# Two negating reductions in place of a max and a scaled copy: the row maxima of a causal attention layer on eight cores

**Trace summary.** One profiled execution on the slowest core, in us unless ns is written; L12 is line 12 of the kernel. 1 busy time (PEld: TensorE's weight loads), 2 busy tenths in 40 slices (PEclk: granted clock), 3 DMA queues, 4 the chain that ended last, 5 costly groups with the idle time before them and its releaser, 6 DMA issues.

```text
span 214.9 us, 3855 instructions; the slowest of 8 cores (213.4 to 214.9 us)
## 1 busy us (share of the span) xinstructions
PE 185.6 (86%) x1478; PEld 132.2 (62%) x1478; DVE 155.4 (72%) x361; ACT 96.9 (45%) x174; POOL 102.9 (48%) x125
## 2 busy tenths in 40 slices
PE   8997999249994998968999999999999895999970
PEld 8875988137763886735544555455555575888850
DVE  0355999999895679559899898989732629836284
ACT  3558058404543023235658575757789540221200
POOL 8535077937694000192617776855542345262500
PEclk9999999958997699995799999999999999589998
DMA  6999027159997999999306993899084200000001
GB/s 122 278 318 298 17 69 280 59 143 137 120 178 94 93 93 180 223 129 142 135 0 93 125 150 129 121 125 173 11 228 163 55 0 3 2 0 0 3 37 61
DMA packets 16755, 24.64 MB, mean 115 GB/s; under 512 B 2784, under 2 KB 7520, under 8 KB 16608
## 3 DMA queue, kind: packets, MB, share of 16 engines
q1 hardware_dynamic: 16736, 24.39, 61.1%
HBM read 19.93 MB, written 4.46 MB: 113 GB/s over the span
## 4 chain that ended last, share of the span: by engine, by line
PE 36%; DVE 27%; DMA 18%; SPq 6%; POOL 5%; ACT 3%; issue 3%; POOLq 0%
DMA k_parts_d<-parts 9%; PE ps L1118 7%; PE ps L1068 7%; PE ps L1104 7%; DMA wq_raw<-in_wqT 6%; DMA q_parts_d<-parts 4%; PE ps L266 4%; DVE ps L774 4%; DVE wvl L718 4%; PE ps L268 4%; PE ps L267 4%; DVE swap L698 3%; DVE swap L696 2%; DVE mneg L792 2%; SPq L326 2%
## 5 line engine op out<-in xcount | busy, mean ns | idle before, releaser
L630 ACT ACTIVATE pt<-ps 128x480 f32<-128x480 f32 (+1 forms) x80 | 43.7, 558 | 25.1 <-PE ps L1104 24.8
L1068 PE MATMUL ps<-khr,qbd 128*128 128x512 f32 (+2 forms) x96 | 36.4, 433 | 6.2 <-ACT vb L548 3.0
L774 DVE CUSTOM_DVE_ANT_0 ps<-ps,cmask 128x128 f32<-128x128 f32 (+3 forms) x64 | 30.4, 508 | 5.8 <-PE ps L1068 5.5
L414 POOL TENSOR_SCALAR_AFFINE_SELECT pt<-pt 128x128 f32<-128x128 f32 x64 | 18.0, 308 | 32.1 <-ACT pt L630 32.1
L1104 PE MATMUL ps<-qst,kst 112*128 112x224 bf16 (+7 forms) x256 | 31.1, 237 | 0.4 <-issue 0.4
L1118 PE MATMUL ps<-pt,vb 128*32 128x32 f32 (+7 forms) x512 | 28.1, 297 | 1.1 <-ACT yts L605 0.6
L776 DVE TENSOR_REDUCE mx<-ps 128x1 f32<-128x512 f32 x32 | 21.8, 688 | 6.1 <-PE ps L1068 5.9
L1068 PEld LDWEIGHTS ps<-khr,qbd 128*128 128x128 f32 x96 | 17.9, 207 | 12.3 <-DVE mx L774 4.0
L1104 PEld LDWEIGHTS ps<-qst,kst 112*128 112x128 bf16 x256 | 15.7, 102 | 12.5 <-issue 5.8
L266 PE MATMUL ps<-wvh,xh 128*128 128x512 f32 x32 | 14.3, 446 | 7.4 <-DVE wvl L718 7.4
L399 POOL TENSOR_TENSOR turn<-turn,swap 128x1024 f32<-128x1024 f32 x4 | 12.4, 3100 | 14.1 <-DVE swap L698 14.1
(11 more groups left out here) (170 smaller groups left out, 400.0 us busy)
## 6 DMA issues: line engine op xcount, KB each, us to landing
kst<-k_parts_d SPq DMA_DIRECT2D x24, 256.0 KB, 11.3
k_parts_d<-parts SPq DMA_DIRECT2D x4, 768.0 KB, 12.0
x_raw<-in_xT SPq DMA_DIRECT2D x8, 256.0 KB, 7.2
wbl_raw<-in_B_T SPq DMA_DIRECT2D x2, 1024.0 KB, 9.4
qst<-q_parts_d SPq DMA_DIRECT2D x6, 256.0 KB, 10.8
wk_raw<-in_wkT SPq DMA_DIRECT2D x4, 256.0 KB, 6.6
wq_raw<-in_wqT SPq DMA_DIRECT2D x1, 1024.0 KB, 12.2
cs<-in_cs SPq DMA_DIRECT2D x1, 1024.0 KB, 14.3
```

Source lines behind the costliest of these rows:

```text
L414: gp.affine_select(out=blk, in_=blk, compare_op=ALU.is_ge, fill=0.0, base=SHARE - 1, pattern=[[0, HG], [SHARE, QB]], channel_multiplier=-1 ...
L630: act.activation(dst, src, ACT.Exp, scale=float(HD) ** -0.5).then_inc(S("exp_done"), 1)
L774: last = ve.tensor_tensor_reduce(blk, blk, cmask[:, BANK - nk * P:], 1.0, NEG, ALU.add, ALU.max, m[:, 0, qb:qb + 1])
L1068: last = pe.matmul(out[:, col:col + nk * P], qbd[g % QBD_BUFS][:, qb].rearrange("p h q -> p (h q)"), khr[:, a, P * k0:P * (k0 + nk)], star ...
```

**Timings so far.**

- time, median of 3: 218.45 us
- the profiled execution's own time: 216.62 us
- span of its slowest core (core 6): 214.9 us
- busy: TensorE / VectorE / ScalarE / GpSimd: 86% / 72% / 45% / 48%
- share of the chain that ended last: TensorE / VectorE / DMA: 36% / 27% / 18%

**Task.**

```python
scores = jnp.einsum('bhqd,bhkd->bhqk', q, k) / jnp.sqrt(jnp.asarray(hd, x.dtype))
scores = jnp.where(causal, scores, jnp.asarray(-jnp.inf, x.dtype))
attn = jax.nn.softmax(scores, axis=-1)
y = jnp.einsum('bhqk,bhkd->bhqd', attn, v)
```

**Change tried.**

`merge_max` no longer reads back the f32 maxima. It runs the reduction over the 16 partial maxima twice, both times negated: once to f32 (`m`), once to bf16 (`neg[:, 0]`). With `m` negated already, the split becomes a plain subtraction instead of a scalar_tensor_tensor. The wait between the two operations of the merge (`link`) is gone, and the split waits for the f32 result by a semaphore of its own. Everything else stays.

```diff
                 ve.wait_ge(S("max_read"), NMB * (g + 1))
-                link(ve.tensor_reduce(m[:], mx[g % 2][:].rearrange("p s j -> p j s"), AX.X, ALU.max))
+                both = mx[g % 2][:].rearrange("p s j -> p j s")
+                ve.tensor_reduce(m[:], both, AX.X, ALU.max, negate=True).then_inc(S("max_merged"), 1)
                 if g >= 2:
                     ve.wait_ge(S("rows_full"), g - 1)
-                ve.tensor_scalar(neg[:, 0], m[:], -1.0, None, ALU.mult).then_inc(S("max_first"), 1)
+                ve.tensor_reduce(neg[:, 0], both, AX.X, ALU.max, negate=True).then_inc(S("max_first"), 1)
 
             def split_max(g):
 
                 m, neg = mall[g % 2], mneg[g % 2]
+                ve.wait_ge(S("max_merged"), g + 1)
                 ve.wait_ge(S("max_first"), g + 1)
-                ve.scalar_tensor_tensor(out=neg[:, 1], in0=m[:], scalar=-1.0, in1=neg[:, 0], op0=ALU.mult,
-                                        op1=ALU.subtract).then_inc(S("max_negated"), 1)
+                ve.tensor_tensor(neg[:, 1], m[:], neg[:, 0], ALU.subtract).then_inc(S("max_negated"), 1)
```

**Outcome.** Faster: a run takes 1.4% less time than it did.

The kernel after took 215.25 us, the median of four runs (213.74 to 216.19), beside 218.67 us for the kernel before (four runs, 217.83 to 223.23). The run of 223.23 us is of a slower state that some executions show whatever the kernel, and it is left out of the ratio; without it the median before is 218.45 us. The ratio is 0.986 with a 95% interval of 0.9824 to 0.9897: faster by 1.4%, or 218.45 x 0.014 = 3.1 us.

What follows compares the result with a forecast made beforehand. A chain of waits passing between VectorE and TensorE once per group of about 10 us was taken as the bound. Four groups' 2.0 us plus 0.2 us of links and short stall: 218.45 - 2.2 = 216.3 us, range 214.6 to 218.0.

Steps and rivals of the forecast that it cites:

- the gain of a group: Head groups: about 0.5 us gained in each group, 2.0 us in four groups.
- The cause: Merge of maxima: the scaled copy waits for GpSimd's building of masked queries, 4.2 us excess; a second reduction takes 0.17 us.
- the dropped waits together with one short stall: Merge and split: dropped links and the short stall of one copy (0.30 us) give 0.2 us over the kernel.
- The split inherits part of the wait: Split after the merge: with two SBUF operands it comes up near 116.5, waits until 117.0, ends near 117.2, against 117.83.
- The step that missed: Transpose of the maxima: TensorE idles only 0.52 us before it, then runs into its own work, so about 0.5 us a group.
- both engines over 90% busy: Head groups, 96 to 156 us: VectorE and TensorE both over 90% busy.
- The strongest rival: Split: it blocks VectorE until GpSimd is done, TensorE's chain fills the rest; 218.4 us, or 219 with colder clock; no separate chance.

**Why the prediction was right, and which step of it missed.**

The forecast was a gain of 2.2 us (from 218.45 to 216.3, range 214.6 to 218.0). Measured were 215.25 us and a ratio of 0.986, a gain of about 3.1 us. The mechanism and the direction held and the time lies in the range; the gain of a group was put too low.

**The cause, which held.** Before, the negated bf16 high part of the row maxima was a tensor_scalar from SBUF to SBUF on VectorE. In five of the eight head groups it came up while GpSimd was building the masked queries of a later group, an instruction of 1.89 us that waits for the same maxima matmuls. It then stood until that instruction was over: on the slowest core four of its eight instances took 1.08 to 1.21 us for 0.17 us of work and a fifth 0.30, and VectorE's queue stood with it. A tensor_reduce does not wait there: it took 0.16 us in the middle of the same GpSimd instruction. Replacing the copy by the reduction takes this wait off the path, and that is the gain. This is shown from both sides. With GpSimd's instruction cut to 0.40 us and VectorE's code as before, every copy took 0.17 us and the kernel 214.5 us. With one unread scaled copy added to the new code, that copy took 1.20 us and the kernel 217.52 us. Beside both stood 217.85 us for the kernel before.

The Trainium skill states this as a rule, in "SBUF — State Buffer", section "Who interferes with whom": VectorE and GpSimd share a pair of SBUF ports that one instruction holds to its end, tensor_scalar can enter a mode that uses the pair, and tensor_reduce on trn2 cannot. By that rule the reduction does not wait, and the copy does if it runs in such a mode; the trace agrees: 1.20 us against 0.16 us beside the same instruction.

**What the dropped wait and the simpler split are worth: nothing.** The forecast gave 0.2 us to the dropped waits together with one short stall. With only the copy replaced, and both the wait in the merge and the scalar_tensor_tensor of the split kept, the kernel took 215.25 us, a ratio of 0.9858 against 0.986 for the full change, and the steady periods were the same, 9.35 to 9.40 us. The wait of about 0.1 us was hidden, since the split stands until GpSimd's instruction ends whether it comes up sooner or later.

**The split inherits part of the wait, as forecast.** An operation with two operands in SBUF waits for GpSimd too: the split went from 0.16 to 0.46 to 0.52 us in four groups. The size was a little off. The forecast put its end 0.17 us behind the end of GpSimd's instruction, its full length; it ends 0.03 us behind it, as the copy did before. So the split ends 0.80 us sooner than before, not the 0.66 us forecast. The same section of the Trainium skill says that a VectorE instruction with two SBUF inputs contends with a GpSimd instruction that reads SBUF; the trace agrees, with 0.52 us against 0.16 us alone.

**The step that missed: how much of it TensorE lets through.** The forecast took the 0.52 us that TensorE idled before the transpose of the maxima as a cap on the gain of a group, and so put 0.5 us in each of four groups. The three steady periods gained 0.80 us each, from 10.17 to 9.37 us, as much as the split came sooner. The idle time before one instruction isn't the whole of TensorE's slack. In the same period of the kernel before, another 0.17 us lay before a maxima matmul behind the spreading:

```profile
131.13 0.51 PE L1068 MATMUL ps<-khr,qbd 128*128 128x512 f32 x1 [0.17 <-DVE mx L776]
```

And TensorE was busy 0.15 us less for the same 115 matmuls in the kernel after (9.48 to 9.33 us). Together the idle time fell by 0.65 us and the busy time by 0.15: the 0.80 us. Busy time that shrinks with the same work was probably in part waiting, which the rows do not show directly. For the same reason 9.33 of 9.37 us busy is no proof of a full engine: in the kernel after with GpSimd's instruction cut to 0.40 us as well, the period fell on to 9.11 us.

One reading was slightly high: the forecast had both engines over 90% busy from 96 to 156 us. TensorE was, with 57.0 of 60 us; VectorE was busy 54.0, just under 90%. Nothing in the sum hangs on it.

**Where the 3.1 us lie.** By the means over the eight cores, the span from the second merge to the last fell from 57.61 to 54.38 us. The first two periods gave 0.60 and 0.67 us, the three steady ones 0.79 each, and the last was 0.43 us longer: 0.60 + 0.67 + 3 x 0.79 - 0.43 = 3.2 us. So part was given back, at a place that the forecast did not have (below). This agrees with the 3.1 us of the timed runs more closely than it can prove: the second merge itself started at 96.4 us in the profiled execution of the kernel before and at 97.5 us in that of the kernel after, and between 96.4 and 97.5 in all six profiles, so that the mean span of these two executions differs by only 2.3 us. The steady periods, alike on all cores within 0.04 us, are the firmer evidence. The strongest rival, that the wait merely moves to the split and nothing is gained, failed because the split comes up 0.6 to 0.7 us later after the start of GpSimd's instruction than the copy did (1.40 against 0.72 us in the merge near 116 us), when 0.49 of the 1.89 us are left.

**What to carry to other kernels.**

A tiny VectorE operation whose longest instance is many times its shortest, and ends when a GpSimd instruction ends, is probably waiting for GpSimd, and making that instruction short shows whether it is; look at min and max of a line, not at its mean, and lay the two engines' timelines beside each other. Such an operation can be replaced by one that does not wait (here a reduction over twice as many elements in place of a copy), and what stands behind it should be looked at too, as an operation with two SBUF operands takes over what is left of the wait. When VectorE and TensorE pass the path back and forth, compare the whole period of the loop before and after, not one idle gap, and don't read a busy share near 100% as proof that an engine is full.

**What the runs showed of the hardware that was not expected.**

TensorE stops at one place in the last period that still has maxima matmuls, and the faster kernel stops there more. In the middle of eight like matmuls of one step, after the fifth, it idles with nothing in the profile that it waits for. The matmul timeline of core 1 of the kernel after:

```profile
148.01 0.41 PE L1119 MATMUL ps<-pt,vb 128*32 128x128 f32 x5
149.11 0.41 PE L1119 MATMUL ps<-pt,vb 128*32 128x128 f32 x3 [0.69 <-issue]
```

In the kernel before this gap shows on one core of eight (0.32 us), with the scaled copy put back on none, in the kernel after on five (0.25 to 0.69 us), and with the copy replaced and nothing else changed on all eight (0.30 to 0.79 us). With GpSimd's instruction made short it shows on four cores in the kernel before (0.30 to 1.13 us) and on all eight in the kernel after (0.35 to 0.91 us). In the kernel after, the last period is 9.00 to 9.45 us on the five cores that stop, and 8.36 to 8.64 us on the three others, about as before (8.38 to 8.68 us, and 9.12 us on the core that stops). The stops account for more than half of what was given back: by the means over the eight cores they grew by 0.26 us, and the last period by 0.43 us. The rest was not traced.

Core 1 by stretches, first before, then after (columns as above; the last but one is the DMA engines' busy share):

```profile
147.00:148.00 1.00, 1.00 (x14) 0.53 (x12) 1.00 (x1) 0.61 (x2) 0.87 (x2) 1.00 1.10 324
148.00:148.50 0.50, 0.50 (x9) 0.42 (x5) 0.43 (x3) 0.02 (x1) 0.50 (x1) 1.00 0.97 361
148.50:149.00 0.50, 0.50 (x10) 0.21 (x9) 0.50 (x2) 0.49 (x1) 0.50 (x3) 1.00 0.14 37
```
```profile
147.00:148.00 1.00, 1.00 (x13) 0.51 (x12) 1.00 (x4) 0.51 (x2) 1.00 (x3) 1.00 0.90 329
148.00:148.40 0.40, 0.40 (x6) 0.15 (x6) 0.40 (x3) 0.40 (x1) 0.40 (x1) 1.00 0.07 10
148.40:148.80 0.40, 0.02 (x2) 0.00 (x0) 0.40 (x1) 0.00 (x0) 0.40 (x1) 1.00 0.06 20
```

A burst of DMA transfers ends at about 148.0 us in the kernel after, and TensorE comes to these eight matmuls right behind it, at 148.01. In the kernel before the burst ends at about 148.5 us and TensorE comes to the place 1.3 us later:

```profile
149.78 0.50 PE L1118 MATMUL ps<-pt,vb 128*32 128x128 f32 x8
```

So the faster kernel reaches the place closer behind the burst. But the DMA engines are all but idle during the stop itself (busy share 0.06), so TensorE is not simply standing while the transfers run. Whether the stop has to do with the burst at all was not tried, and its cause stays open.
